# A fused embedding, attention and channel-mix layer: earlier and later loads split, first stack copies issued by two engines, new orders on all engines

## What was changed

- Constants (the unit matrix and a triangle) lose their four planes of zeros in DRAM; the planes are cleared on VectorE. The unit matrix is loaded at the start and has its own semaphore; the triangle is loaded later.
- The last block of the token weights loses its padding rows (80 of 128 remain), and its products go over 80 rows.
- The weights of q, k and v and their bias are loaded as before, right behind the token weights. The rotation table and the triangle are loaded only when the fourth gather of the first sequence has landed; the other weights follow.
- For the first sequence the stack copies with j = 0 are issued by SyncE, those with j = 1 by ScalarE. For the others SyncE issues all, as before.
- The orders of all five engines are new throughout, and so are the PSUM buffers of many steps; there are fewer fill steps in the head and they stand elsewhere.

```diff
@@ ORDER @@
     "sp": (
-        "loadqkv.0 loadrest.0 sh0.0 sl0.0 neg.0 sh1.0 mh.0 ml.0 sl1.0 mh.1 ml.1 yo.0 mh.2 ml.2 sh0.1 sl0.1 mh.3 yo.1 "
...
+        "loadqkv.0 loadrope.0 loadrest.0 sh0.0 neg.0 sl0.0 mh.0 ml.0 sl1.0 sh1.0 mh.1 ml.1 yo.0 mh.2 ml.2 sl0.1 sh0.1 "
...
     "pe": (
-        "warm.0 fill0.0@3 fill1.0@3 fill2.0@3 fill3.0@3 fill4.0@3 fill5.0@3 fill6.0@3 E0.0@A fill7.0@3 fill8.0@2 E1.0@L "
-        "fill9.0@3 h0.0@A fill10.0@3 E3.0@L E2.0@B fill11.0@3 fill12.0@1 h1.0@L E1.1@A x0.0@C fill13.0@3 fill14.0@1 "
-        "E0.1@A fill15.0@2 v0.0@C fill16.0@2 x1.0@L fill17.0@3 fill18.0@3 R0.0@B I0.0@L E2.1@C h0.1@B E3.1@L bias.0@A "
-        "R1.0@C h1.1@A E1.2@C v1.0@L E3.2@C I1.0@B E0.2@L x0.1@A E2.2@C h0.2@L M0.0@A M1.0@B h1.2@C M2.0@A M3.0@B x1.1@C "
...
+        "warm.0 fill23.0@1 fill4.0@2 fill8.0@3 fill17.0@1 E0.0@B fill5.0@1 fill10.0@2 fill13.0@3 fill18.0@1 fill6.0@3 "
+        "E1.0@C h0.0@A E2.0@B E3.0@A fill11.0@3 fill7.0@3 h1.0@A fill3.0@1 E0.1@B fill9.0@2 fill12.0@2 x0.0@A fill19.0@3 "
+        "E1.1@L fill1.0@2 v0.0@C E2.1@B x1.0@A E3.1@L R0.0@C I0.0@L E0.2@B bias.0@A h0.1@C h1.1@A E1.2@C R1.0@B v1.0@A "
+        "I1.0@L E3.2@B h0.2@C x0.1@A x1.1@L E2.2@B M0.0@C M1.0@B M2.0@A h1.2@L M3.0@C M4.0@A fill25.0@1 M5.0@C "
...
     "act": (
-        "E0.0 E1.0 wqkv.0 h0.0 E3.0 E2.0 n10.0 h1.0 x0.0 E1.1 n11.0 x1.0 v0.0 E0.1 hi0.0 E2.1 E3.1 wrest.0 h0.1 h1.1 "
-        "E1.2 v1.0 E3.2 n10.1 E0.2 x0.1 E2.2 hi1.0 n11.1 h0.2 h1.2 x1.1 T.0 v0.1 n10.2 U1.0 U2.0 U0.0 v1.1 U3.0 E1.3 "
...
+        "E1.0 E0.0 h0.0 E2.0 E3.0 wqkv.0 h1.0 x0.0 E0.1 n11.0 E1.1 E2.1 x1.0 v0.0 E3.1 hi0.0 wrest.0 h0.1 E0.2 h1.1 E1.2 "
+        "tl0.0 th0.0 n10.1 v1.0 E3.2 h0.2 x0.1 x1.1 E2.2 hi1.0 h1.2 th1.0 T.0 U0.0 U1.0 tl1.0 v0.1 v1.1 U2.0 hi0.1 T.1 "
...
     "dve": (
-        "vset.0 idx.0 kset.0 wqkv.0 s10.0 cast.0 s11.0 x0.0 x1.0 R0.0 I0.0 add0.0 lo0.0 bias.0 R1.0 wrest.0 s10.1 s11.1 "
...
+        "idx.0 kset.0 s10.0 n10.0 wqkv.0 s11.0 x0.0 x1.0 vset.0 R0.0 I0.0 add0.0 bias.0 cast.0 lo0.0 s10.1 s11.1 R1.0 "
...
     "pool": (
-        "gather0.0 gather1.0 gather2.0 gather3.0 qset.0 gather0.1 gather1.1 p10.0 gather2.1 p11.0 gather3.1 gather0.2 "
...
+        "gather0.0 gather1.0 gather2.0 gather3.0 gather0.1 gather1.1 gather2.1 p10.0 gather3.1 gather0.2 p11.0 gather1.2 "
@@ -237,7 +238,8 @@
         minus_half = sb("minus_half", [P, TB])
 
 
-        ids_in, tok_in, cst_in, qkv_in, rope_in, rest_in = (sem(f"{x}_in") for x in ("ids", "tok", "cst", "qkv", "rope", "rest"))
+        ids_in, tok_in, eye_in, tri_in, qkv_in, rope_in, rest_in = (
+            sem(f"{x}_in") for x in ("ids", "tok", "eye", "tri", "qkv", "rope", "rest"))
         gathered = [sem(f"gathered{j}") for j in range(TB)]
 
         consts_set, emb_set, neg_set, stack_set, neg_in, warm_set, cast_done = (
@@ -299,6 +301,24 @@
 
             return ps[SLOT[step, key]][:, e, :]
 
+        def stack_copies(engine, c, part, b, halves):
+            if b == 0:
+                engine.wait_ge(stack_set, 2)
+            engine.wait_ge((qk_hi_done, qk_lo_done)[part], KC * b + c + 1)
+
+            if b > 0:
+                last = NG * (b - 1) + 2 * c + 1
+                engine.wait_ge(filled, max(place(f"M{k}", last) for k in range(NM)))
+                engine.wait_ge(filled, max(place(f"U{k}", last) for k in range(NE)))
+            src = (qk_hi, qk_lo)[part]
+            for k in range(3):
+                for s, (stack, of) in enumerate(((qs, Q_PART[k]), (ks, K_PART[k]))):
+                    if of != part:
+                        continue
+                    for j in halves:
+                        engine.dma_start(stack[2 * k + j:P:8, HG * c:HG * c + HG, :].bitcast(F32),
+                                         src[R64 * s:R64 * s + R64, c, j, :].bitcast(F32)).then_inc((hi_in, lo_in)[part][c], 16)
+
 
         def sync_part(sp, item, key):
             b = G = key
@@ -306,7 +326,11 @@
             if item == "loadqkv":
                 sp.dma_start(stage, w_qkv.rearrange("(k p) c -> p k c", p=P)).then_inc(qkv_in, 16)
                 sp.dma_start(bqk[:], b_qk).then_inc(qkv_in, 16)
+            elif item == "loadrope":
+
+                sp.wait_ge(gathered[TB - 1], 16)
                 sp.dma_start(rope[:], cos_sin).then_inc(rope_in, 16)
+                sp.dma_start(cst[:, TB, :], consts[:, 1, :]).then_inc(tri_in, 16)
             elif item == "loadrest":
 
                 sp.wait_ge(gathered[TB - 1], 16)
@@ -322,26 +346,7 @@
                     sp.dma_start(ks[R64 * e + KQK:R64 * e + R64, :, :].bitcast(F32), neg.unsqueeze(1).to_broadcast([2, HP, T])).then_inc(neg_in, 16)
             elif item[:2] in ("sh", "sl"):
 
-                c, part = int(item[2]), int(item[1] == "l")
-                if b == 0:
-                    sp.wait_ge(stack_set, 2)
-                if part == 0:
-                    sp.wait_ge(qk_hi_done, KC * b + c + 1)
-                else:
-                    sp.wait_ge(qk_lo_done, KC * b + c + 1)
-
-                if b > 0:
-                    last = NG * (b - 1) + 2 * c + 1
-                    sp.wait_ge(filled, max(place(f"M{k}", last) for k in range(NM)))
-                    sp.wait_ge(filled, max(place(f"U{k}", last) for k in range(NE)))
-                src = (qk_hi, qk_lo)[part]
-                for k in range(3):
-                    for s, (stack, of) in enumerate(((qs, Q_PART[k]), (ks, K_PART[k]))):
-                        if of != part:
-                            continue
-                        for j in range(2):
-                            sp.dma_start(stack[2 * k + j:P:8, HG * c:HG * c + HG, :].bitcast(F32),
-                                         src[R64 * s:R64 * s + R64, c, j, :].bitcast(F32)).then_inc((hi_in, lo_in)[part][c], 16)
+                stack_copies(sp, int(item[2]), int(item[1] == "l"), b, (0, 1) if b > 0 else (0,))
             elif item in ("mh", "ml"):
 
                 j = int(item == "ml")
@@ -385,9 +390,9 @@
         @block.sync
         def _(sp):
             sp.dma_start(ids_sb[:], ids).then_inc(ids_in, 16)
-            sp.dma_start(cst[:], consts).then_inc(cst_in, 16)
+            sp.dma_start(cst[:, 0, :], consts[:, 0, :]).then_inc(eye_in, 16)
             sp.dma_start(wtok[:, 0:EC - 1, :], w_tok[0:(EC - 1) * P, :].rearrange("(k p) c -> p k c", p=P)).then_inc(tok_in, 16)
-            sp.dma_start(wtok[:, EC - 1, :], w_tok[(EC - 1) * P:EC * P, :]).then_inc(tok_in, 16)
+            sp.dma_start(wtok[0:EL, EC - 1, :], w_tok[(EC - 1) * P:EW, :]).then_inc(tok_in, 16)
             for item, key in ORDER["sp"]:
                 sync_part(sp, item, key)
             sp.wait_ge(stored, 32 * B)
@@ -407,7 +412,7 @@
                 slot_free(pe, item, key)
                 if k == 0:
                     if G == 0:
-                        pe.wait_ge(cast_done, 1)
+                        pe.wait_ge(cast_done, 2)
                     pe.wait_ge(hi_in[g // 2], 16 * 8 * (G // NG + 1))
                     pe.wait_ge(lo_in[g // 2], 16 * 4 * (G // NG + 1))
                 width, n = P * (tb + 1), len(pairs)
@@ -474,7 +479,7 @@
                 tb = int(item[1])
                 slot_free(pe, item, key)
                 if b == 0:
-                    pe.wait_ge(cst_in, 16)
+                    pe.wait_ge(eye_in, 16)
                     pe.wait_ge(emb_set, 1)
                 pe.wait_ge(gathered[tb], 16 * (b + 1))
                 for c in range(EC):
@@ -489,7 +494,8 @@
                     tb = 2 * u + j
                     pe.wait_ge(*read_out(f"E{tb}", b))
                     for c in range(EC):
-                        mm = pe.matmul(bank(item, key)[:, C * j:C * j + C], embT[:, tb, c, :], wtok[:, c, :],
+                        n = P if c < EC - 1 else EL
+                        mm = pe.matmul(bank(item, key)[:, C * j:C * j + C], embT[0:n, tb, c, :], wtok[0:n, c, :],
                                        start=(c == 0), stop=(c == EC - 1))
                 mm.then_inc(filled, 1)
             elif item[0] in "xz":
@@ -694,6 +700,8 @@
                 if b > 0:
                     act.wait_ge(hi_in[c], 16 * 8 * b)
                 act.activation(qk_hi[:, c], rot[0][:], ACT.Copy).then_inc(qk_hi_done, 1)
+            elif item[:2] in ("th", "tl"):
+                stack_copies(act, int(item[2]), int(item[1] == "l"), b, (1,))
             elif item in ("Z0", "Z1"):
                 c = int(item[1])
                 act.wait_ge(filled, place(item, b))
@@ -865,7 +873,9 @@
                 dve.tensor_scalar(row_id[:], row_t[:], float(ROWS + 1), None, ALU.min).then_inc(rows_done, 1)
             elif item == "cast":
 
-                dve.wait_ge(cst_in, 16)
+                dve.wait_ge(eye_in, 16)
+                dve.wait_ge(tri_in, 16)
+                dve.memset(cst[:, 1:TB, :], 0.0)
                 dve.memset(mbf[:], 0.0).then_inc(cast_done, 1)
                 dve.wait_ge(cast_done, 1)
                 dve.tensor_copy(mbf[0:R64, 0, 0:R64], cst[0:R64, 0, 0:R64])
@@ -1059,7 +1069,7 @@
```

(5 more changed lines are left out.)

## What the kernel has to compute

```python
# x: ids (32, 512); C = 256; 16 heads of 16; three vocabulary buckets of widths 256, 64, 16
h = sum over the buckets: where(mask_i, t_i[id] @ w_i, 0)
def attn(x):                       # x = layernorm(h)
    q, k, v = heads(x, wq, bq), heads(x, wk, bk), heads(x, wv, bv)
    q, k = rope(q), rope(k)        # t*cos - t'*sin, t*sin + t'*cos
    att = softmax(where(causal, q @ k.T * 16 ** -0.5, -inf))
    return (att @ v) @ wp.T + bp
h = h + attn(layernorm(h))
def ffn(x):                        # x = layernorm(h)
    xp = x shifted by one token
    r = sigmoid((mu_r * x + (1 - mu_r) * xp) @ W_r.T)
    k = (mu_k * x + (1 - mu_k) * xp) @ W_k.T
    return r * (square(relu(k)) @ W_v.T)
out = h + ffn(layernorm(h))
```

## Where the time went without the edit

| what | before |
| --- | --- |
| time, median of 3 | 295.17 us (294.3 to 296.12) |
| profiled execution: time, span of its slowest core | 296.38 us, 294.6 us |
| spans of the eight cores | 289.5 to 294.6 us |
| TensorE busy | 269.3 us (91%) |
| VectorE, ScalarE, GpSimd busy | 211.8, 173.9, 166.8 us |
| granted clock of TensorE, mean per core | 0.975 to 0.994 |
| DMA | 24.60 MB, mean 83 GB/s |

### Profiler output for the unedited kernel

How to read it: one execution, slowest core, us unless ns; L and a number is a source line. 1 busy time by engine, 2 the same in 40 slices (tenths; PEclk the granted TensorE clock), 3 DMA queues, 4 the chain that set the end, 5 groups by cost and what they waited for, 6 DMA issues and landing times.

```text
span 294.6 us, 6105 instructions; the slowest of 8 cores (289.5 to 294.6 us)
## 1 busy us (share of the span) xinstructions
PE 269.3 (91%) x2092; PEld 175.5 (60%) x2092; DVE 211.8 (72%) x531; ACT 173.9 (59%) x276; POOL 166.8 (57%) x211
## 2 busy tenths in 40 slices
PE   8979999688998898999899999999799998889994
PEld 3457678465643544467565677664447655658783
DVE  6052476559897795797789779977966978366874
ACT  1034256314766737666589766567836687875770
POOL 4633456921937567352877488275963893657410
PEclk9999999689999999999999999999869999999999
DMA  6997579712005614421601351253153121000013
GB/s 155 186 70 174 52 57 209 165 50 73 4 10 136 148 48 135 128 59 29 191 19 41 100 153 48 63 147 105 39 154 83 31 81 44 2 4 0 0 38 107
DMA packets 19572, 24.60 MB, mean 83 GB/s; under 512 B 6837, under 2 KB 10806, under 8 KB 19542
## 3 DMA queue, kind: packets, MB, share of 16 engines
q1 hardware_dynamic: 18774, 21.46, 26.8%
q0 software_dynamic: 768, 2.75, 9.3%
HBM read 7.42 MB, written 2.20 MB: 33 GB/s over the span
## 4 chain that ended last, share of the span: by engine, by line
PE 54%; DMA 11%; DVE 9%; ACT 8%; issue 6%; POOL 6%; SPq 4%; ACTq 0%; DVEq 0%; POOLq 0%
PE ps_pv L460 8%; DMA emb<-in_table,row_id 5%; PE ps_L L569 5%; PE ps_L L514 4%; ACT probs L647 3%; PE ps_L L527 3%; DMA qs<-qk_lo 3%; DVE rot L921 3%; SPq L343 2%; PE ps_C L429 2%; PE ps_A L429 2%; PE ps_B L429 2%; PE ps_A L446 2%; PE ps_C L492 2%; PE ps_C L446 2%
## 5 line engine op out<-in xcount | busy, mean ns | idle before, releaser
L1000 POOL TENSOR_SCALAR_AFFINE_SELECT probs<-probs 128x512 f32<-128x512 f32 x64 | 40.0, 638 | 44.4 <-ACT probs L647 44.3
L460 PE MATMUL ps_pv<-probs,vx 128*17 128x128 f32 (+3 forms) x512 | 44.4, 444 | 1.1 <-POOL probs L1000 0.5
L851 DVE CUSTOM_DVE_ANT_0 ps_A<-ps_A,cst 128x512 f32<-128x512 f32 (+1 forms) x46 | 28.1, 653 | 9.7 <-PE ps_A L429 9.3
L647 ACT ACTIVATE probs<-ps_C 128x1024 f32<-128x1024 f32 (+2 forms) x35 | 29.3, 837 | 7.0 <-PE ps_C L446 6.9
L647 ACT ACTIVATE probs<-ps_B 128x1024 f32<-128x1024 f32 (+2 forms) x32 | 28.5, 892 | 8.1 <-PE ps_B L446 8.1
L647 ACT ACTIVATE probs<-ps_A 128x1024 f32<-128x1024 f32 (+2 forms) x29 | 26.4, 911 | 10.0 <-PE ps_A L446 9.9
L851 DVE CUSTOM_DVE_ANT_0 ps_C<-ps_C,cst 128x512 f32<-128x512 f32 (+1 forms) x44 | 27.0, 653 | 4.4 <-PE ps_C L429 4.4
L851 DVE CUSTOM_DVE_ANT_0 ps_B<-ps_B,cst 128x384 f32<-128x384 f32 (+1 forms) x38 | 22.9, 644 | 3.8 <-PE ps_B L429 3.6
L1008 POOL DMA_INDIRECT emb<-in_table,row_id x16 | 16.0, 1000 | 15.3 <-PE ps_L L481 4.9
L460 PEld LDWEIGHTS ps_pv<-probs,vx 128*17 128x17 f32 x512 | 10.2, 96 | 17.0 <-issue 8.5
L588 PE MATMUL ps_pv<-warm 128*128 128x512 bf16 x74 | 18.5, 380 | 0.7 <-ACT y_raw L654 0.7
(11 more groups left out here) (363 smaller groups left out, 706.3 us busy)
## 6 DMA issues: line engine op xcount, KB each, us to landing
qs<-qk_hi SPq DMA_DIRECT2D x32, 128.0 KB, 2.5
ks<-qk_hi SPq DMA_DIRECT2D x32, 128.0 KB, 2.4
ks<-qk_lo SPq DMA_DIRECT2D x16, 128.0 KB, 2.4
qs<-qk_lo SPq DMA_DIRECT2D x16, 128.0 KB, 2.4
y<-y_raw SPq DMA_DIRECT2D x48, 32.0 KB
inv_rows<-inv_dram SPq DMA_DIRECT2D x12, 128.0 KB
out_h<-gate SPq DMA_DIRECT2D x6, 256.0 KB, 2.2
probs<-in_w_qkv SPq DMA_DIRECT2D x1, 768.0 KB
```

The costliest lines, as they stand in the source:

```text
L460: mm = pe.matmul(ps_pv[32 * hd:32 * hd + D + 1, P * sbk:T], vx[par][:, sbk, HG * g + hd, :], probs[sbk][:, hd % 2, hd // 2, :], start=(sbk ...
L647: act.activation(to, src, ACT.Exp, scale=SCALE).then_inc(emptied[SLOT[item, key]], 1)
L851: dve.tensor_tensor_reduce(out=src, in0=src, in1=mask[:, T - width:T], scale=1.0, scalar=LOWEST, op0=ALU.add, op1=ALU.max, accum_out=rowma ...
L1000: pool.affine_select(out=diag, in_=diag, compare_op=ALU.is_ge, fill=0.0, base=0, pattern=[[0, HG], [1, P]], channel_multiplier=-1).then_in ...
```

## On the chip

The edit saved 0.64% of the run time.

| | before | after |
| --- | --- | --- |
| time, median | 295.96 us (20 runs, 293.38 to 298.64) | 294.5 us (20 runs, 291.42 to 312.19) |
| ratio to before | | 0.9936, 95% interval 0.9908 to 0.9964 |
| profiled execution: spans of the eight cores | 289.5 to 294.6 us | 281.8 to 292.7 us |
| the same, median core | 291.4 us | 284.8 us |

The ratio leaves out the executions in which one die was slower than the other or that lay far above the fastest, eight of the twenty after; the medians of all twenty give 0.995. The metric is the slowest of eight cores. Against the profile before, the median core gained 6.6 us, the fastest 7.7 us and the slowest 1.9 us: the cores now lie 10.9 us apart instead of 5.1.

The account below looks back on a forecast made before the run. Behind 62 us TensorE was taken as the bound, 49.42 of 50 us in the fullest stretch. Gathers, stack copies, clock and added VectorE work summed as 295.2 - 3.5 - 2.5 - 1 + 0.5 = 288.7 us, range 283 to 295.

Parts of the forecast that it names:

- The gathers end earlier, 3.5 us: Head: some 816 KB leave the queues ahead of the embedding-row gathers, shortening the first wait of 14.06 us by 3.5 us.
- Two queues for the stack copies, 2.5 us: Before the first score product: two queues issue the twelve copies in half the time; 2.5 us counted after longer landing.
- A shorter wait gives back 1 us of lowered clock: Around 55 us: TensorE idled, then ran twelve products in 5.31 us at a lowered clock; 1 us may come back.
- strongest way to a longer time: Fewer head fills lower the clock for some 10 us and new orders interlock worse behind 62 us: 299 us; slower 0.07.
- The body counts 0, plus or minus 3 us: Behind 62 us: TensorE is the bound with the same work, so the new order counts 0, uncertain by 3 us each side.

## Review

### Why the prediction was wrong

The main cause of the measured outcome: the gain comes from the new orders (and PSUM buffers) of the steps behind the first score product, and most of it is lost again in a head, the stretch up to that product, that became longer and uneven. The body, from there to the last eviction of y_raw, fell from 204.4 to 194.2 us on the median core; the head rose from 53.7 to 57.2 us there and from 55.0 to 61.8 us on the slowest core. With the new orders alone, loads and copies as before, the kernel took 293.4 us (ratio 0.995, interval 0.991 to 0.999), with a body of 195.3 us; the whole change has 0.9936 (0.9908 to 0.9964), so loads and copies add nothing that can be told. With the new loads under the old orders it took 298.16 us, 0.9% more than before, with a body of 204.4 us. The prediction had it the other way round: 6.5 us won in the head and nothing in the body.

1. **"The gathers end earlier, 3.5 us."** The event is right, its worth is wrong. The first sequence's gathers end at 17.87 us on the slowest core instead of 21.09 us. The step that failed is the one from "a transfer ends earlier" to "the head ends earlier": it followed one wait and not the next consumers of the bytes that were moved behind. With the new loads alone, under the old orders, the gathers ended some 2.5 us earlier and the head was 56.4 us instead of 53.7: VectorE stood 5.3 to 8.2 us for the triangle, now loaded late, and TensorE 2.0 to 4.2 us for VectorE. In the whole change the late loads stand in other places. The DMA engines were busy 0.83 from 28 to 45 us, TensorE waited 1.5 to 4.1 us for one gather of the second sequence, and the bias product, which needs the last of the weights, started at 41.53 us on the slowest core (38.62 us in the profile before). But the late loads are not why the median head is longer than before: with the new orders and the old loads it was 58.6 us, with both new 57.2 us. Between two separate series of executions, under the new orders, the fastest core went from 284.7 to 282.8 us and the slowest from 290.9 to 291.9 us when the new loads and copies were added. (The prediction also counted four planes of zeros, 256 KB; the constants lose three, 192 KB, and the triangle's 64 KB are moved behind. The 256 KB ahead of the gathers are right all the same.)

2. **"Two queues for the stack copies, 2.5 us."** Wrong, it is worth nothing here. SyncE's first copy is issued at 41.29 us and ScalarE's from 53.63 us on (slowest core), since they stand in ScalarE's list behind evictions that wait for TensorE. With all copies on SyncE the head took 57.7 us against 57.2. In the profile before the last copy really ended a wait of TensorE, 2.70 us on the slowest core and 0.7 to 2.9 us on the eight, 1.35 us in the median, so that even there 2.5 us was too much. In the new order TensorE reaches the first score product later for other reasons: no core of the changed kernel waits in front of it, with one queue or with two. The Trainium skill, "DMA: Bandwidth & Descriptors", section "Issuing engines are not separate DMA queues", says that a second issuing engine saves only the sequencer's time for the issue; the traces agree, with 0.6 us for an issue on either engine.

3. **"A shorter wait gives back 1 us of lowered clock."** The lowered clock that was meant, around the first score product of the kernel before, stood on two cores of eight (3.4 us lost on the slowest, 1.7 us on another) and is gone. More came in earlier. Before, no core had a lowered clock ahead of 54 us. Afterwards TensorE idled 1.5 to 4.1 us for a gather (the second sequence's fourth block) and up to 6.3 us for the last weights in front of the bias product. It was granted 1.2 GHz for 3.4 us at 31 to 39 us on four cores, for 10 us on one and for 17 us in all on the slowest. Four cores had 3.4 us of it at 11 to 15 us, while the first gathers were awaited, and the fastest core none: 0 to 8.5 us of loss in the head. Twelve products took 5.5 us on the slowest core; on the fastest the same twelve took 2.9 us. The prediction named this, fewer fills and a lowered clock for some 10 us, as its strongest way to a longer time, and put it at nothing in the sum. With 28 products of zeros put into the two long waits the kernel took 291.05 us, and its cores lay 3.2 to 6.3 us apart in four executions instead of 6.9 to 12.4; the lowest mean clock of a core was 0.982 to 0.991 instead of 0.957 to 0.973. The time by itself (interval 0.9786 to 0.9968) can't be told from the whole change. The Trainium skill, "TensorE: Matmul & The Clock Gate", Part 1, says that the lower level is the default and that activity releases it; the trace agrees, as on the slowest core the full level is back at 51.0 us, after TensorE had worked without a wait since 41.53 us.

4. **"The body counts 0, plus or minus 3 us."** This is the largest miss, in the other direction. From the first score product to the last eviction of y_raw the median core took 204.4 us before and 194.2 us after. TensorE's idle time there fell from 13.6 to 7.3 us and its busy time, for the same work, from 190.9 to 186.9 us: 10.3 us together. A stretch of lowered clock between 205 and 219 us, on all eight cores before (3.4 us lost on the median core, of 5.1 us in its whole body), is gone. The forecast took "49.42 of 50 us busy" from the fullest stretch for the whole body. On the same core the stretch from 200 to 250 us had 46.51 us busy at a clock of 0.93, and 62 to 100 us 33.48 of 38 us: there was room for an order to win.

5. **The tail**, 33.4 against 33.7 us, is unchanged although it has fewer fills; the prediction had no term for it.

6. **The metric.** The median core gained 6.6 us in the profile and 3.7 us over the executions (290.6 to 286.9), the slowest 1.9 and 1.2 us (1.9 us by the ratio). The prediction computed one core's path and took it for the slowest of eight. Body gain (about 10 us) less head loss (3.5 us) makes 6.5 us on the median core, by chance near the 6.5 us forecast, by terms that were all different. The slowest core's head grew by 6.7 us and its body fell by 8.9 us, and its time is the one that counts. 3.4 us of that body are a lowered clock at 112 to 119 us that only this core had; in two variants of the changed kernel one or two cores had the same, and why it comes is not shown.

What stays open: which placements or PSUM buffers within the new body bring the 9.6 us was not taken apart. Moving the two waiting steps of TensorE behind work that was ready, without fills, left the head at 61.2 us: the idle time reappeared in front of PSUM buffers and the next gather. That the new head order is some 5 us longer even with the old loads is shown; where these 5 us come from is not traced to one step. The traces name two places: the first gather, with fourteen fewer products of zeros ahead of it and a lowered clock between 11 and 20 us on all eight cores, and the transpose of the third sequence's fourth block, which takes the PSUM buffer that VectorE is still reading (2.7 to 2.8 us of idle time on seven cores). No run changed either alone.

### What to carry to other kernels

Deferring a load can do no more than move its wait: name the next consumer of each deferred byte on every engine, in queue order, and ask what stands behind it. Read "the engine is full" from the whole stretch with its granted clock, not from the fullest piece; the body held 13.6 us of idle time and up to 5.1 us of lowered clock, and new orders alone won 9 us of it. When the metric is the slowest of several cores, a change that makes the waits on DMA differ by core can lose at the slowest what it wins on the median. Here products of zeros in two such waits brought the cores closer together (four executions).

### What the runs showed of the hardware

The same program on eight cores at the same time had its first score product between 54.1 and 61.8 us, with the same work ahead of it: 0 us of lowered clock on one core, 8.5 us on another. In the body before, the clock fell on all eight cores between 205 and 212 us although no wait of TensorE from 196 to 214 us was longer than 0.9 us; on the slowest core these windows (columns as above) led up to it:

```profile
200.00:205.00 5.00, 4.50 (x52) 2.03 (x50) 3.77 (x10) 4.47 (x8) 2.83 (x7) 1.00 0.39 108
205.00:210.00 5.00, 3.99 (x32) 1.50 (x30) 4.32 (x15) 3.85 (x6) 4.11 (x7) 1.00 0.20 51
210.00:215.00 5.00, 3.99 (x30) 2.99 (x30) 3.44 (x9) 4.29 (x8) 3.83 (x5) 0.65 0.16 46
```

Here many short gaps stand before the lower level, where in the head one long wait did.
